# Row-sum and constant terms of seven relations written into PSUM by ScalarE, and a new order of calls

**Trace summary.** The page is one execution under the profiler, slowest core; times in us unless marked ns, Lnnn a source line. Parts: engine busy times, 40 slices in busy tenths (PEclk is TensorE's granted clock), DMA queues, the critical chain, the costliest instruction groups (busy, mean ns, idle before and its releaser), DMA issues.

```text
span 96.6 us, 2630 instructions; the slowest of 8 cores (94.8 to 96.6 us)
## 1 busy us (share of the span) xinstructions
PE 86.3 (89%) x956; PEld 67.1 (69%) x956; DVE 75.8 (78%) x262; ACT 49.1 (51%) x126; POOL 57.3 (59%) x104
## 2 busy tenths in 40 slices
PE   1999989894958999999999999999999799999940
PEld 0356757794958999944477754377799699799930
DVE  5587999994997789893799985006999999966881
ACT  3212499999298499976920004330003514436890
POOL 4144380004796504689779986999964904877710
PEclk9999999999999999999999999999999999999999
DMA  2989940850937020000000000000000000000033
GB/s 74 232 203 301 324 152 20 221 221 7 363 98 277 34 88 7 2 2 4 0 3 0 0 3 7 0 0 0 0 0 0 7 0 0 0 0 0 0 109 109
DMA packets 2952, 6.92 MB, mean 72 GB/s; under 512 B 502, under 2 KB 1917, under 8 KB 2429
## 3 DMA queue, kind: packets, MB, share of 16 engines
q1 hardware_dynamic: 2653, 6.51, 22.0%
q10 hardware_dynamic: 288, 0.27, 0.8%
HBM read 6.24 MB, written 0.53 MB: 70 GB/s over the span
## 4 chain that ended last, share of the span: by engine, by line
PE 73%; DVE 16%; issue 6%; ACT 3%; POOL 1%; POOLq 0%; DVEq 0%
PE ps L1311 13%; PE ps L1343 7%; PE ps L1350 7%; PE ps L1423 6%; PE ps L1299 6%; PE ps L1365 5%; PE ps L1229 4%; PE ps L1398 4%; PE ps L1371 4%; PE ps L1374 4%; DVE stat L823 2%; PE ps L1389 2%; PE ps L1281 2%; PE ps L1370 2%; PE ps L1234 2%
## 5 line engine op out<-in xcount | busy, mean ns | idle before, releaser
L643 ACT ACTIVATE side<-ps,sd 128x512 fp8e4<-128x512 f32 x32 | 19.2, 734 | 3.6 <-issue 3.6
L367 POOL TENSOR_TENSOR rstd<-ve,half_neg 128x2 f32<-128x2 f32 x16 | 12.1, 760 | 12.4 <-DVE ve L836 12.2
L975 DVE TENSOR_REDUCE hv<-ps 128x128 f32<-128x896 f32 x8 | 8.6, 1087 | 6.9 <-PE ps L1374 6.9
L1311 PE MATMUL ps<-part_lo,late 128*128 128x66 bf16 x128 | 12.6, 193 | 1.4 <-issue 1.4
L1311 PE MATMUL ps<-val,late 128*128 128x66 bf16 x128 | 12.6, 192 | 1.4 <-issue 1.4
L1311 PEld LDWEIGHTS ps<-part_lo,late 128*128 128x128 fp8e4 x128 | 12.0, 96 | 1.5 <-issue 1.5
L1311 PEld LDWEIGHTS ps<-val,late 128*128 128x128 fp8e4 x128 | 12.0, 97 | 1.5 <-issue 1.5
L1311 PE MATMUL ps<-rest,late 128*128 128x66 bf16 x128 | 12.6, 193 | 0.0
L1311 PEld LDWEIGHTS ps<-rest,late 128*128 128x128 fp8e4 x128 | 12.0, 96 | 0.0
L688 ACT ACTIVATE val<-ps,scales 128x128 f32<-128x128 f32 x8 | 2.5, 366 | 12.7 <-PE ps L1398 12.7
L405 POOL TENSOR_TENSOR rest<-val 128x528 f32<-128x528 f32 x2 | 2.4, 1222 | 9.4 <-DVE val L896 9.4
(11 more groups left out here) (160 smaller groups left out, 257.6 us busy)
## 6 DMA issues: line engine op xcount, KB each, us to landing
adj_tr<-in_adj_t SPq DMA_DIRECT2D x2, 1024.0 KB, 9.5
adj_in<-in_adj SPq DMA_DIRECT2D x2, 1024.0 KB, 5.9
w_sb<-in_w_nodes SPq DMA_DIRECT2D x1, 448.0 KB, 3.6
out_y<-late SPq DMA_DIRECT2D x3, 128.0 KB, 1.7
x_in<-in_x SPq DMA_DIRECT2D x1, 256.0 KB, 3.9
b_sb<-in_b SPq DMA_DIRECT2D x1, 256.0 KB, 3.9
w_norm<-norm_dram SPq DMA_DIRECT2D x1, 256.0 KB, 3.1
last_sb<-in_last_in SPq DMA_DIRECT2D x1, 193.0 KB, 7.9
```

The source lines that it names most:

```text
L367: G.tensor_tensor(rstd[n][g][:, cut], ve[n][g][:, cut], half_neg[:, cut], ALU.pow).then_inc(pow_ok[n], 1)
L643: last = A.activation(side[n % SIDES][:, t, :].rearrange("p (t n) -> p t n", t=T), scores, ACT.Sign, bias=sd[g][:, 0, h, t:t + 1], scale=- ...
L975: V.tensor_reduce(best[g][:, k, :], banks(g, B_REL[k], 2).rearrange("p a n -> p (a n)")[:, F:(RELS + 1) * F] .rearrange("p (r f) -> p f r" ...
L1311: last = mm(bank(g, B_HEADS[g][q][i // 2])[:, o:o + VAL], pos[g][h][:, t, i * P:(i + 1) * P], parts[g][n][:, t, h, :], start=False, stop=( ...
```

**Timings so far.**

- time, three runs: 98.46 us median (97.89 to 98.57)
- the profiled execution: 98.37 us, span 96.6 us on its slowest core
- spans of the cores: 94.8 to 96.6 us, clock 0.992 to 1.000
- busy on that core: TensorE 89%, VectorE 78%, GpSimd 59%, ScalarE 51%
- chain that ended last: TensorE 73%, VectorE 16%, issue 6%, ScalarE 3%
- reduction over seven relations, 128x896: 8 of 1,087 ns on VectorE
- ScalarE copy, 128x512, PSUM to SBUF: 588 ns

**Computes.**

```python
h = max(layernorm(x), 0)
shifted = roll(eye, 1, axis=0)
A_list = [adj, adj, shifted, adj.T, adj.T, shifted.T, eye]          # seven relations
HW  = einsum('bnf,rfo->rbno', h, W[:, :F]) + einsum('rd,rdo->ro', W_edges, W[:, F:])[:, None, None, :]
AHW = einsum('rbnm,rbmo->rbno', A, HW)
x = x + max(AHW, over relations) + b
```

**Modification.** ScalarE writes the terms with c_r into the PSUM banks, as a scaled copy of c_r per node (`seeds`), and TensorE's products are accumulated on top with start=False. The relation without a matrix product of adj gets its constant in the same way, so the folding of one constant into the bias b1 goes. The constants of all seven relations are spread over the partitions by seven small products (`edge_rows`) and one pair of ScalarE copies (`edge_constants`). The bf16 parts, their transposes and their trip through DRAM go. h1's transpose becomes a product with the identity. One small filler product starts the columns of bank 3 that no head writes. The calls of all engines have a new order.

```diff
+            def relation_ps(g, k):
+                first, second = bank(g, B_REL[k]), bank(g, B_REL[k] + 1)
+                if k % 2 == 0:
+                    return second, first[:, F:4 * F]
+                return first, second[:, 0:3 * F]
 # SyncE
-            def spread_edge_rows():
...
+            sync.wait_ge(top_ps, nth(far))
             load_adj(0)
...
-            spread_edge_rows()
 # GpSimd: edge_parts, bias_with_edges and, in degree_sums, the bf16 parts of the sums are gone
...
-                pool.wait_ge(s_b1, 1)
+                pool.wait_ge(s_b1_in, 16)
                 G.tensor_tensor(x1b[g][:], x1[g][:], b1_sb[:], ALU.add).then_inc(x1b_ok, 1)
 # ScalarE
-            def sums_across(g):
...
+            def edge_constants():
+                act.wait_ge(s_c_ps, 1)
+                A.copy(c_bc[:, 0:4, :].rearrange("p r f -> p (r f)"), bank(far, 2))
+                A.copy(c_bc[:, 4:RELS, :].rearrange("p r f -> p (r f)"), bank(far, 3)[:, 0:3 * F]).then_inc(s_c, 1)
+
+            def seeds(g, k):
+                act.wait_ge(s_c, 1)
+                act.wait_ge(row_sum, nth(g))
+                act.wait_ge(col_sum, nth(g))
+                if k == 0:
+                    act.wait_ge(h1t_sb, nth(g))
+                    act.wait_ge(atht_sb, nth(g))
+                elif k == 1:
+                    act.wait_ge(num_ok, nth(g, 2, 2))
+                    act.wait_ge(aht_sb, nth(g))
+                else:
+                    act.wait_ge(best_ok, nth(g, k - 1, T))
+                both, ident_rel = relation_ps(g, k)
+                A.copy(ident_rel, c_bc[:, 4:RELS, :].rearrange("p r f -> p (r f)")).then_inc(seed_id_ok, 1)
+                A.activation(both[:, 2 * F:4 * F], c_bc[:, 2:4, :].rearrange("p r f -> p (r f)"), ACT.Copy,
+                             scale=sums[g][:, 0, k:k + 1])
+                A.activation(both[:, 0:2 * F], c_bc[:, 0:2, :].rearrange("p r f -> p (r f)"), ACT.Copy,
+                             scale=sums[g][:, 1, k:k + 1]).then_inc(seed_sum_ok, 1)
...
             row_sums(0)
             low_weights(1)
             column_sums(0)
-            row_sums(1)
-            sums_across(0)
-            h1_transposed(0)
-            product_ath(0)
-            column_sums(1)
-            product_ah(0)
-            product_ah(1)
-            h1_transposed(1)
-            sums_across(1)
+            product_ath(0)
+            h1_transposed(0)
+            seeds(0, 0)
+            product_ah(0)
+            seeds(0, 1)
+            seeds(0, 2)
+            seeds(0, 3)
+            row_sums(1)
+            column_sums(1)
             h2_transposed(0, 0)
             product_ath(1)
+            h1_transposed(1)
+            seeds(1, 0)
+            product_ah(1)
+            seeds(1, 1)
             h2_transposed(0, 1)
+            seeds(1, 2)
+            seeds(1, 3)
 # VectorE: edge_sums is gone, apply0(1, 0) moves behind scores(0), and around the relations
...
+            variance(1, 1, 1)
+            apply1(1, 0)
+            apply1(1, 1)
             largest(0, 0)
-            variance(1, 1, 0)
-            aggregate(1, 1, 1)
-            variance(1, 1, 1)
-            center(1, 1, 0)
             largest(0, 1)
-            apply1(1, 0)
-            center(1, 1, 1)
+            largest(0, 2)
             residual1(0, 0)
-            apply1(1, 1)
-            largest(0, 2)
+            stats(2, 0, 0)
             largest(0, 3)
 # TensorE
             def edge_rows():
-                mm(bank(1, 2)[0:RELS, 0:F], edge_mix[:], w1_edge, start=True, stop=True)
-                mm(bank(1, 3)[:, 0:F], edge_mix[:, RELS - 1:RELS].broadcast_to([RELS * REL, P]), w1_edge, start=True,
-                   stop=True).then_inc(s_c_ps, 1)
+                for r in range(RELS):
+                    last = mm(bank(far, 2 + r // 4)[:, (r % 4) * F:(r % 4 + 1) * F],
+                              edge_mix[:, r:r + 1].broadcast_to([RELS * REL, P]), w1_edge, start=True, stop=True)
+                last.then_inc(s_c_ps, 1)
...
-                        last = tr(bank(g, B_H1T)[:, t * P:(t + 1) * P], h1[g][:, t, :], ident[:])
+                        last = mm(bank(g, B_H1T)[:, t * P:(t + 1) * P], h1[g][:, t, :], ident[:], start=(t == 0),
+                                  stop=(t == T - 1), skip_group_check=True)
...
             def relation(g, k):
-                mm(b, h1t[g][:, blk], w1_sb[:, 4:7, :], start=True, stop=False, skip_group_check=True)
-                mm(b[:, 0:2 * F], sum_rows[g][:, blk], c_rows[:, 4 * F:6 * F], start=False, stop=True,
-                   skip_group_check=True)
-                mm(a, sum_rows[g][:, blk], c_rows[:, 0:4 * F], start=True, stop=False, skip_group_check=True)
-                mm(a[:, 2 * F:4 * F], atht[g][:, blk], w1_sb[:, 2:4, :], start=False, stop=False, skip_group_check=True)
-                mm(a[:, 0:2 * F], aht[g][:, blk], w1_sb[:, 0:2, :], start=False, stop=True, skip_group_check=True
+                pe.wait_ge(seed_id_ok, nth(g, k + 1, T))
+                mm(ident_rel, h1t[g][:, blk], w1_sb[:, 4:7, :], start=False, stop=True, skip_group_check=True)
+                pe.wait_ge(atht_sb, nth(g))
+                pe.wait_ge(seed_sum_ok, nth(g, k + 1, T))
+                mm(both[:, 2 * F:4 * F], atht[g][:, blk], w1_sb[:, 2:4, :], start=False, stop=False, skip_group_check=True)
+                pe.wait_ge(aht_sb, nth(g))
+                mm(both[:, 0:2 * F], aht[g][:, blk], w1_sb[:, 0:2, :], start=False, stop=True, skip_group_check=True
                    ).then_inc(hw_ps, 1)
...
             product_ath(0)
-            sums_across(0)
             product_ah(0)
             relation(0, 0)
             relation(0, 1)
+            h1_transposed(1)
             relation(0, 2)
             relation(0, 3)
-            sums_across(1)
-            h1_transposed(1)
+            product_ath(1)
+            h2_transposed(0, 0)
             product_ah(1)
-            h2_transposed(0, 0)
-            product_ath(1)
             h2_transposed(0, 1)
+            conv_linear(0, 0)
             relation(1, 0)
             relation(1, 1)
-            conv_linear(0, 0)
+            conv_linear(0, 1)
             relation(1, 2)
-            conv_linear(0, 1)
             relation(1, 3)
```

More of the change, by code:

```diff
@@ L97, in graph_kernel @@
         edge_in = sb("edge_in", [RELS * REL, F + RELS + 1])
-        w1_edge, edge_sign, edge_w = edge_in[:, 0:F], edge_in[:, F:F + RELS], edge_in[:, F + RELS:F + RELS + 1]
+        w1_edge, edge_pick, edge_w = edge_in[:, 0:F], edge_in[:, F:F + RELS], edge_in[:, F + RELS:F + RELS + 1]
         edge_mix = sb("edge_mix", [RELS * REL, RELS])
[L100 to L104, removed]
+        c_bc = sb("c_bc", [P, RELS, F])
         b1_sb = sb("b1_sb", [P, T, F])
@@ L128, in graph_kernel @@
         scales = each("scales", [P, 3, T])
-        sum_left = each("sum_left", [P, 2, T])
-        sum_cols = each("sum_cols", [P, T, P], bf16)
-        sum_rows = each("sum_rows", [P, N], bf16)
         b2_dis = each("b2_dis", [P, T, F])
@@ L250, in graph_kernel @@
         y_ok = [sem(f"y_ok{c}") for c in range(len(PIECES))]
[L252 to L258, removed]
+        s_ident, s_const, s_wa_ps, s_w0, s_mix, s_c_ps, s_c, s_w3, s_units = (
+            sem(n) for n in ("s_ident", "s_const", "s_wa_ps", "s_w0", "s_mix", "s_c_ps", "s_c", "s_w3", "s_units"))
+        col_sum, row_sum, own_ok, deg_in, deg_out, deg_ok, b2_ok, seed_id_ok, seed_sum_ok = (
+            sem(n) for n in ("col_sum", "row_sum", "own_ok", "deg_in", "deg_out", "deg_ok", "b2_ok", "seed_id_ok",
+                             "seed_sum_ok"))
         stat_ok = [sem(f"stat_ok{n}") for n in range(5)]
@@ L547, in _ @@
             deviation(1, 0, 1)
-            edge_parts(3)
-            degree_sums(0)
+            laplace_weights()
             add_bias(1)
@@ L552, in _ @@
             rows_without_edges(1, 1)
-            bias_with_edges()
-            degree_sums(1)
             deviation(1, 1, 0)
-            add_b1(0)
+            degree_sums(0)
             deviation(1, 1, 1)
             degrees(0)
-            conv_bias(0)
+            centered_weights()
+            add_b1(0)
             node_scales(0)
             deviation(2, 0, 0)
+            degree_sums(1)
+            conv_bias(0)
+            conv_scale(0, 0)
+            laplace_bias(0)
             own_blocks(0)
-            laplace_bias(0)
+            deviation(2, 0, 1)
+            conv_scale(0, 1)
+            add_b1(1)
             degrees(1)
-            conv_scale(0, 0)
-            add_b1(1)
-            deviation(2, 0, 1)
+            conv_bias(1)
+            own_blocks(1)
+            deviation(2, 1, 0)
             node_scales(1)
[L569 to L573, removed]
+            variance(3, 0, 0)
             conv_scale(1, 0)
@@ L576, in _ @@
             conv_scale(1, 1)
-            variance(3, 0, 0)
+            variance(4, 0, 0)
+            deviation(4, 0, 0)
+            laplace_scale(0, 0)
             laplace_bias(1)
```

(168 more changed lines are left out.)

105 lines of the change are left out of this document (21 added, 84 removed).

**Effect.** The edit saved 1.3% of the run time.

| | before | changed |
|---|---|---|
| time, median of five runs each | 98.46 us (97.89 to 99.36) | 97.20 us (97.06 to 98.90) |
| ratio to before, 95% interval | | 0.9869 (0.9822 to 0.9915) |
| median span of the eight cores | 95.55 us | 94.55 us |

The change made the kernel 1.3% faster, inside the forecast range and at the forecast median.

The account below looks back on a forecast made before the run. TensorE was taken to bound the kernel where the change acts (busy all 8.60 us from 47.40 to 56.00 us). Sum: 98.46 - 2.2 + 0.7 + 0.7 - 0.5 = 97.2 us, between 95.8 and 98.9.

Parts of the forecast that it names:

- The work removed: TensorE in the relations: eight pairs of bf16 products, 2.64 us, go; with the changed transposes, net 2.2 us less.
- The wait for the seeds: Relations with k of 2 and 3: seeds stand behind the reduction; partly filled waits give back 0.7 of the 2.2 us.
- The start: At the kernel's start: the shorter VectorE order may return 0.5 us.
- The last layers: Later in the kernel: VectorE, as full as TensorE, swallows some 0.7 us more of the gain.
- The strongest way to slower: Four relations each wait about 0.8 us for reduction and seeds, other graph late: 99.8 us; over 1% slower had chance 0.14.

**Why the prediction was right in its sum and wrong in two terms.**

The main cause of the 1.3 us (98.46 to 97.20, ratio 0.9869) is work that left TensorE in the relation stages, where it is busy without a hole: two bf16 products in each of the eight relations, 0.33 us a pair. The stages run from the first product of graph 0's first relation to graph 0's first conv product. With two bf16 products with zero operands of the old shapes put back into each of the eight relations of the changed kernel, the time rose to 99.53 us (ratio to before 1.0136, interval 1.0038 to 1.0233) and the two graphs' relation stages grew from 21.78 to 23.76 us, against 23.54 before the change. In median distances over the eight cores the balance is 1.76 us gained in the relation stages, 0.28 between graph 0's first product with adj and its relations and 0.16 behind them, and 1.24 lost in the start: some 1.0 us.

- **The work removed: right.** The prediction took 0.33 us for each relation's two bf16 products, 2.64 in all, and a net 2.2 us less after the transposes of the sums (0.44 less) and h1's transposes made as products (0.9 more). The pair took 0.32 to 0.33 us wherever it ran, and h1's transposes as products take 0.89 us instead of 0.45 in graph 1, with another 0.06 of waiting on some cores.
- **The wait for the seeds: right in size, only partly in place.** It was put at 0.7 us, given back because in the last two of a graph's four relations ScalarE's seeds stand between the reduction and the products. The two relation stages should have shrunk by 2.64 us for the products and 0.22 for graph 1's transposes of the sums, less 0.44 for its transposes of h1, so by 2.42 us. They shrank by 1.76, so 0.66 us went into waits. On the core looked at, the waits are for the last of the three seeds, in the second and third relation of graph 0 (1.75 and 1.74 us instead of 1.51) and the third of graph 1 (1.74); the last relation of both graphs has none. With the seeds left out the stages shrank by another 0.46 us, and relations took 1.51 us: the reduction, which the forecast counted in the wait, makes none by itself. What was left was a wait for VectorE at h2's transpose.
- **The start: wrong.** The prediction let a shorter VectorE order return 0.5 us. The projection began 0.16 us earlier, but from there to graph 0's first product with adj the kernel takes 32.02 us instead of 30.62, 1.40 more, of which 0.45 is h1's transpose, counted already. So this term is some +0.8 us and not -0.5. What failed is the reading of VectorE's order as shorter: it ends the last scaling of graph 0's h1, which TensorE needs, 31.07 us after the projection on all eight cores, where before it was 29.80 to 29.96 on four cores and later on the rest. A `low_sums` of graph 1 now stands right before it, 0.41 us of this; TensorE stands idle for 0.42 us between the halves of h1's transpose on one core looked at. It is mainly the order: the old kernel with the new order at both ends has this scaling end at 30.95 us on most cores and lost 0.8 us (ratio 1.0083), 0.68 of it in this stretch. The changed kernel ends the scaling only 0.1 us later, so the new constants can have added no more than that to it. The old opening put back into the changed kernel did not win it back (32.02 became 32.27 us; ratio 0.9918). There the constants' copies delay ScalarE, and VectorE's scaling took 1.48 us beside a GpSimd addition instead of 0.64. The stretch also holds pauses of TensorE of 1.12 to 1.87 us on four of the eight cores, at one point, with no releaser in the trace; the kernel before has such pauses too, and their cause stays open.
- **The last layers: wrong.** The prediction let VectorE swallow 0.7 us of the lead there. From the first conv product to the second laplace product the changed kernel takes 15.97 us against 16.08; nothing was swallowed. The fear was not idle: without the two products in the old kernel, in its old order, this stretch grew to 16.73 and the time fell only by 0.7 us (ratio 0.9927), and with the seeds left out of the changed kernel it grew to 16.87 on two of the eight cores. The last layers' order is not what saves it, since the changed kernel with the old one there runs as fast (ratio 0.9885, stretch 16.05). The changed kernel calls `conv_linear(0, 0)` ahead of graph 1's relations, and on the core looked at its TensorE goes from the last relation's last product (68.33) to the first conv product (68.77) with no wait, where the old order without the two products waited 0.55 us for the conv inputs. Which of the moved calls is needed for that was not tried.

The start came out 1.3 us longer than forecast and the last layers 0.9 us shorter (15.97 + 9.33 against 16.08 + 9.38, where 0.7 more had been forecast). They mostly offset each other: that 97.2 us was both forecast and measured is in part luck. In the median spans the gain is 1.00 us, in the times 1.26. The strongest way to slower (99.8 us) did not come about: ScalarE's sums of graph 1 ended at 57.97 us on the core looked at, and graph 1's first relation began at 61.97 without a wait.

A reading to beware of: on the core looked at, the chain of waits of the changed kernel gives GpSimd 27% and TensorE 26%, where before it was TensorE 74%; on the four cores with the longest spans TensorE has 50 to 55%. Yet TensorE is busy for 14.50 of 14.50 us from 45.50 to 60.00 us, and products put back there cost time. A chain followed back by semaphores shows one path, and others beside it can be as good as full.

**What to carry to other kernels.**

Work taken from a full engine counts only as far as the others keep step: the same two products were worth 0.7 us when taken from the old kernel, and 2.6 us of time (1.2 to 4.0 by the intervals) or 2.0 us of stage time when put back into the reordered one. When a wait is moved onto the path, lay independent calls of the full engine into it, as the transposes of the other graph were here. Judge a change of order together with the mechanism that it serves, and measure both ends of the kernel, as its cost can sit ahead of its gain: here it stood in h1's transpose, before the first relation.

**What the runs showed of the hardware.**

- An addition on VectorE with both inputs in SBUF (128x256) took 0.42 to 0.49 us alone or at the very end of GpSimd's work, and 1.54 us when it began inside a run of four GpSimd additions that took 1.70 us; it ended 0.28 us after them. The Trainium skill, "SBUF — State Buffer", section "Who interferes with whom", says that a VectorE operation with two SBUF inputs contends with GpSimd's reads and that the later one blocks; these rows agree, and here VectorE stayed blocked through the rest of the run of four. In the kernel before, another such addition took 1.41 us beside a GpSimd addition of 1.27 us, and in the changed kernel that GpSimd addition is gone and VectorE's takes 0.43.
- Two scalings on VectorE (128x128, one input in SBUF and a scale per partition) took 0.64 us together, and 1.48 us when the first began 0.06 us after a GpSimd addition of 1.26 us.
- Four fp32 transposes of 128x128 took 0.45 us, and four fp32 products with the identity that do the same took 0.89 us and twice as many entries.
- A ScalarE copy from SBUF into PSUM takes 0.48 us for 384 columns, and a scaled one 0.46 to 0.47 for 256, and the starts of three seeds lie 0.42 us apart; a relation's seeds take 1.29 us.
- In all eight relations per core products were added on top of values that ScalarE had laid into PSUM (0.48 us for the first of the three seeds), with no product in between that starts the bank. The Trainium skill, "PSUM — Partial Sum Buffer", section "The four PSUM rules", states that a write by ScalarE does not change the bits that decide between adding and overwriting. By that rule the filler product in bank 3 and h1's transpose as a product serve to prepare the banks. No run here took them away.
